# Attention slots: keys turned right after the features, scores moved next to the contexts, masks later

**Profiler page.** The page is one execution under the profiler, slowest core; times in us unless marked ns, Lnnn a source line. Parts: engine busy times, 40 slices in busy tenths (PEclk is TensorE's granted clock), DMA queues, the critical chain, the costliest instruction groups (busy, mean ns, idle before and its releaser), DMA issues. The chain is left out here.

```text
span 1423.9 us, 33748 instructions
## 1 busy us (share of the span) xinstructions
PE 1338.8 (94%) x12000; PEld 1174.4 (82%) x12000; DVE 910.7 (64%) x1945; ACT 690.7 (49%) x1266; POOL 553.2 (39%) x504
## 2 busy tenths in 40 slices
PE   7899999978999999999979979899999999999994
PEld 6788888866777777777769867788899999999984
DVE  4876666678788888888854633344655555555547
ACT  2566666544555555555634312222355555555533
POOL 0244554463345445444110061423244444444421
PEclk9899999999999999999999998999999999999998
DMA  6344442124674674564455134543688888888885
GB/s 228 144 135 136 140 151 86 46 58 112 157 189 134 197 211 117 179 192 133 120 161 222 49 106 161 194 147 125 155 232 232 235 234 236 235 234 233 247 266 210
DMA packets 113085, 241.29 MB, mean 169 GB/s; under 512 B 21616, under 2 KB 77296, under 8 KB 105840
## 3 DMA queue, kind: packets, MB, share of 16 engines
q1 hardware_dynamic: 88768, 185.05, 41.9%
q0 software_dynamic: 23088, 54.31, 13.7%
q10 hardware_dynamic: 1152, 0.93, 0.2%
HBM read 150.23 MB, written 64.84 MB: 151 GB/s over the span
## 5 line engine op out<-in xcount | busy, mean ns | idle before, releaser
L2714 PE MATMUL ps<-e_xhl,s_whl 128*128 128x256 f32 x1848 | 245.7, 283 | 0.0
L2714 PEld LDWEIGHTS ps<-e_xhl,s_whl 128*128 128x128 f32 x1848 | 231.1, 189 | 0.2 <-issue 0.2
L2096 PE MATMUL ps<-s_xhl,s_whl 128*128 128x512 f32 x660 | 169.1, 403 | 10.3 <-issue 6.3
L2545 POOL DMA_INDIRECT xs<-e_y,e_slot_id x78 | 122.2, 1567 | 90.8 <-ACT e_y L2579 72.3
L2096 PEld LDWEIGHTS ps<-s_xhl,s_whl 128*128 128x128 f32 x660 | 123.7, 193 | 39.1 <-issue 14.7
L504 POOL TENSOR_TENSOR b_hhl<-b_h,b_hhl 128x512 fp32r<-128x512 f32 x64 | 94.3, 1475 | 129.1 <-ACT b_hhl L757 110.7
L2693 PE MATMUL ps<-s_whl,e_ghl 128*128 128x256 f32 x936 | 139.3, 285 | 0.5 <-issue 0.5
L2793 DVE TENSOR_TENSOR e_g<-ps,e_act_h 128x256 f32<-128x256 f32 x156 | 66.2, 424 | 113.0 <-ACT e_act_h L2592 93.5
L2693 PEld LDWEIGHTS ps<-s_whl,e_ghl 128*128 128x128 f32 x936 | 121.8, 189 | 0.8 <-issue 0.7
L2592 ACT ACTIVATE e_act_h<-ps 128x256 f32<-128x256 f32 x156 | 59.9, 384 | 107.5 <-PE ps L2714 92.2
L599 PE MATMUL ps<-b_w,b_hhl 128*128 128x256 f32 x768 | 104.1, 285 | 2.6 <-POOL b_hhl L504 2.0
(11 more groups left out here) (384 smaller groups left out, 2697.1 us busy)
## 6 DMA issues: line engine op xcount, KB each, us to landing
s_whl<-wlo SPq DMA_DIRECT2D x38, 1024.0 KB, 5.0
s_fs<-s_stage SPq DMA_DIRECT2D x192, 128.0 KB, 4.1
s_whl<-wlo SPq DMA_DIRECT2D x38, 512.0 KB
c_eraw<-in_expert_w POOLq DMA_DIRECT2D x24, 512.0 KB, 6.0
wlo<-c_elo POOLq DMA_DIRECT2D x24, 512.0 KB, 4.5
wall<-in_expert_w SPq DMA_DIRECT2D x8, 1536.0 KB
xg<-b_zeros POOLq DMA_DIRECT2D x13, 780.0 KB, 4.4
e_xr<-xg SPq DMA_DIRECT2D x39, 260.0 KB
```

Of the source, the lines that this page charges most:

```text
L2096: mm = pe.matmul(ps[:, H + 2 * (m % 2) + w, :], whl[:, wp, e, lo:lo + P], xhl[:, k, xp, kd, :], start=q == 0, stop=q == 3 * KD - 1)
L2545: gp.indirect_dma_start(xs, bass.IndirectOffsetOnAxis(ap=slot_id[:, i, b:b + 1], axis=0), y[:, k, b, :], None, compute_op=ALU.add).then_in ...
L2714: mm = pe.matmul(ps[:, H + m, w * SLOT:(w + 1) * SLOT], whl[:, k, wp, lo:lo + P], xhl[:, k, xp, kd, :], start=q == 0, stop=q == 3 * KD - 1)
```

**Starting point.**

| | us |
|---|---|
| median of 3 | 1424.49 (1421.8 to 1428.16) |
| profiled execution, its own time | 1425.53 |
| its span | 1423.9 |
| TensorE (PE) matmul busy, share of span | 1338.8 (94%) |
| VectorE (DVE) busy | 910.7 (64%) |
| ScalarE (ACT) busy | 690.7 (49%) |
| scores L1471, first and last start | 326.0 and 713.6 |
| exponentials L1571 of queries, one | 0.72 |

**Computes.**

```python
qf = _features(q, omega, quad_nodes, quad_weights)   # exp(clip(norm(x) @ omega * sqrt(2s) - s)), 64 features
kf = _features(k, omega, quad_nodes, quad_weights)
...
def step(carry, inp):                                # chunks of 128 rows
    kv_state, k_state = carry
    q_ch, k_ch, v_ch = inp
    kv_prod = jnp.einsum('bhtf,bhtd->bhtfd', k_ch, v_ch)
    kv_cur = jnp.cumsum(kv_prod, axis=2) + kv_state[:, :, None]
    k_cur = jnp.cumsum(k_ch, axis=2) + k_state[:, :, None]
    ctx = jnp.einsum('bhtf,bhtfd->bhtd', q_ch, kv_cur)
    den = jnp.maximum(jnp.einsum('bhtf,bhtf->bht', q_ch, k_cur), 1e-06)
    return ((kv_cur[:, :, -1], k_cur[:, :, -1]), ctx / den[..., None])
```

**Patch.** On TensorE the turned keys come ahead of point B and take over the wait for the exponentials; the scores come behind point B, directly ahead of the contexts. ScalarE's exponentials wait for the scores, no longer for the turned keys, before they overwrite the key features. VectorE reads out the extra work of point B before it masks the scores.

```diff
             def turn_keys(n, u):
+                pe.wait_ge(s["exp_done"], 2 * (n + 1))
                 wait(pe, "kr_ready", n)
...
                     x_steps(i, t, A_)
                     if pair(i, t, 1) is not None:
-                        scores(*pair(i, t, 1))
                         turn_keys(*pair(i, t, 1))
                     x_steps(i, t, B_)
+                    if pair(i, t, 1) is not None:
+                        scores(*pair(i, t, 1))
                     if pair(i, t, 2) is not None:
                         context(i, *pair(i, t, 2))
...
                 wait(act, "pair_done", n - 3)
-                wait(act, "kt_done", n - 1)
+                wait(act, "score_done", n - 1)
...
+                    x_evac(i, t, B_)
                     if pair(i, t, 1) is not None:
                         mask(*pair(i, t, 1))
...
                     if front and t == 4:
                         norm_newton(norm, False)
-                    x_evac(i, t, B_)
                     if pair(i, t, 2) is not None:
                         new_state(*pair(i, t, 2))
```

**Forecast.** TensorE was taken to set the pace in the attention stage, at full clock. From 1424.5 us, 8.8 us of saved pauses were subtracted and 11 us of added waits added: about 1427 us, range 1415 to 1437.

**Effect.** New time over old: 1.0136, so slower.

The changed kernel took 1445.82 us (median of 7 runs, 1441.35 to 1447.36), the kernel before in the same comparison 1424.88 us. The ratio is 1.0136 with a 95% interval of 1.0112 to 1.0159: the change made the kernel slower by about 20 us.

A forecast was written before the change was run, and what follows sets the result against it.

The forecast's parts named there:

- slots 5 and 6: Attention stage: scores no longer run under waits for read-outs; together 1.6 us lost in each of 7 steps, about 11 us.
- the wait before BO 0: Slot 5, point B: VectorE's late read-out of FV 0 sets its end, so 1.16 us of scores come behind it.
- a longer wait was priced at its own length: TensorE in the attention stage, at full clock: each gap or wait moves the end by its full length.
- the saved pause: TensorE's full-to-tiled change, once a slot instead of twice: 0.22 us saved in five slots of 8 steps, about 8.8 us.
- The wait before BO 1: Slot 6: keys end at 559.57, first FN read-out near 560.0, so a new wait of 0.4 us.
- The other side of the forecast: All 64 slots save the pause (14 us), slots 5 and 6 lose about 4 us: 1414 us; faster by over 0.5%: 0.20.

**Why the prediction was wrong.**

**The outcome and its main cause.** 1427 us was forecast, range 1415 to 1437; 1445.82 us was measured, against 1424.88 before. The main cause lies in slots 5 and 6 of each step. There the scores ran while TensorE waited for a read-out of VectorE before the transposes of contexts at point B (BO 0 in slot 5, BO 1 in slot 6), and now they run behind that wait. The longer idle time in slot 5 also lets TensorE's clock fall. With the scores of slot 5 alone put back ahead of point B the kernel took 1430.07 us, with those of slots 5 and 6 put back 1423.42 us. The old kernel with the new order in slots 5 and 6 alone took 1446.34 us.

**Right: the wait before BO 0 is fixed by VectorE.** The forecast said that VectorE is behind with the norms there, so that the 1.16 us of scores, taken out of the wait, are added to the path. The wait grew by 1.2 to 1.3 us, to about 2.3 us, in six of seven steps (in the first, by 0.3 us). In a step at full clock BO 0 started 6.20 us behind the first features of its slot, before and after.

**The step that failed: a longer wait was priced at its own length.** The forecast held that gaps and waits move the end by their full length and no more, with TensorE at full clock, as it was in this stage of the kernel before. But the longer wait changed the clock. Behind the 2.3 us wait it fell to half in five of six steps. With about 0.9 us of that wait filled with repeated transposes, the attention stage (first to last exponential of the queries) went from 405.2 to 397.4 us, though nothing was released earlier. In its six full steps, where the extra work costs nothing, the difference was 8.7 us. So 8.7 us of the loss are clock, and no term of the sum stood for them. The Trainium skill, page "TensorE: Matmul & The Clock Gate", section "Terms", in its entry for the throttle metric, puts the penalty at about the throttled time times (1 - K/N), one half here. The clock records of the changed kernel and of the one with the filled wait differ by 20.5 us at half level in this stage, so the estimate by the page is 10.2 us; the steps measured 8.7 us, and the measurement decides.

**Mis-sized: the gain from the saved pause.** The forecast took slots 6, 7, 0, 1 and 2 of each step at 0.22 us, 1.1 us a step and 8.8 us in all. In a step at full clock slots 7, 0 and 2 gained 0.12, 0.15 and 0.18 us. Slot 3, which it had left out, gained 0.15 us, and slot 4 0.02 us, since a clip of VectorE sets its end: 0.62 us together. Slots 6 and 1 became longer. The 0.22 us were the idle time of the weight load, not a delay of the matmuls: behind four full transposes a tiled group started only 0.10 to 0.16 us later than another full group did. The Trainium skill, page "TensorEngine Tiling (Array Packing)", section "Key Properties", says that changing the tiling mode drains the engine; that a full-to-tiled change fewer in a slot saves about 0.15 us agrees with it. Between scores and contexts, tiled in different shapes, the mode changes too; the contexts start 1.09 us behind the scores, as the full transposes did before the change, so this change costs no more than the one that it replaced.

**Mis-sized: slots 5 and 6, and slot 1 left out.** 1.6 us a step were forecast for slots 5 and 6; at full clock they lost 1.09 and 0.82 us, 1.9 us. The wait before BO 1 came out at 0.76 us, not 0.4, because the end of the turned keys was worked out from modelled matmul durations: four transposes are listed with 0.66 us, but what follows starts about 0.5 us behind their start. Slot 1, for which the sum had no loss, became 0.31 us longer, as the projection at its point B (FQ 1) now reaches its bank before the transposes two pieces ahead (BO 2) have been read out of it, a wait of 0.22 us.

**The sum as it was measured.** Per step at full clock: 1.09 + 0.82 + 0.31 us lost, 0.62 us saved, 1.60 us net. In the six full steps of the stage 9.5 us were lost at full clock and 8.7 us by the clock; with 0.5 us in the steps at both ends that is the 18.7 us by which the stage grew. The other side of the forecast (all pauses exposed, VectorE catching up, 1414 us) did not come: reading point B out ahead of the mask does not help a read-out of point A that was late already. Of the 25 us between the two profiled executions 5 us lie behind the stage, where the changed kernel took 718.8 us instead of 713.5 us. Its mean granted clock was lower there too, 0.96 against 0.98; no run was made on that part, and its cause stays open.

**What to carry to other kernels.**

Before work is moved out from between two pieces of an in-order engine, look whether it is standing in a wait: if what ends the wait comes from an engine that is late for its own reasons, the moved work is added to the path in full. Then ask what the longer idle time does to the clock: the 2.3 us of idle time cost 8.7 us in six steps here on top of their length. And choose the order slot by slot: in the other six slots the new order saved 0.3 us a step on balance, and the kernel that kept it there and had the old one in slots 5 and 6 had the shortest attention stage (383.5 us).

**What the runs showed of the hardware.**

Behind an idle time of 2.2 to 2.3 us TensorE's granted clock fell to half its level in five of six steps of the changed kernel (behind the waits that ended at 400.53, 455.38, 564.79, 619.68 and 674.53 us, not behind the one that ended at 511.46 us). With repeated transposes in the wait, which left 1.33 us of it idle, no such fall came in any of the six. The same wait does not always do it: in the old kernel with the new order in slots 5 and 6 alone, waits of the same length brought a fall in three of six steps. A fall lasted 3.4 us, in one step of each of these two kernels 6.8 us, and the slot then took 12.7 us instead of 10.0. Shorter waits close together (0.82, 0.61 and 1.19 us at the head of the stage) were followed by a fall too.

Doing the four transposes ahead of that wait three times instead of once, 0.9 us of useless work, made the changed kernel faster. It took 1436.09 us beside 1422.81 us of the kernel before, where the changed kernel took 1445.82 beside 1424.88 us: a loss of 13.3 instead of 20.9 us.

TensorE's waits put down to issue between 745 and 1000 us, behind attention, differed between kernels whose code there is the same: 13.2 us before, 13.0 us in the changed kernel, 9.6 us and 0.2 us with three and with five rounds of transposes. The last had the widest spread of times, 1421.03 to 1440.35 us. What decides it stays open.
